# Matrix build of a graph kernel: VectorE's registers loaded for 16 pairs at once, its low comparison made pair by pair between the running sums, and the weights multiplied on ScalarE

### What is the reference?

```python
    for l in range(N_LAYERS):
        msgs = edge_weight[:, None] * h[col]
        pooled = jax.ops.segment_sum(msgs, row, num_segments=N_NODES) + h
        hid = jax.nn.relu(_bn_train(pooled @ W1[l] + b1[l], g1[l], be1[l]))
        rep = hid @ W2[l] + b2[l]
        h = jax.nn.relu(_bn_train(rep, g_out[l], b_out[l]))
```

### What was edited?

The ring of running sums grows from 8 to 32 windows, and registers are loaded for 16 uses at once, not 4. The comparison for 8 uses (128x1600, a tensor_tensor) becomes a tensor_scalar of 128x200 for each use; 12 are made ahead, and then one is issued behind each add. The multiplication by the weights moves from GpSimd (128x1024 for 8 uses) to ScalarE (128x128 with the weight as scale, one for each use). TensorE waits for each use's operands, not for those of a batch. `pick_hi` has 3 sets of 8, not 4.

```diff
-CRING = 8
+CRING = 32
-QUAD = 4
+QUAD = 16
...
-    SETS = 4
+    SETS, LRING, LEADING = 3, 16, 12
...
-        pick_lo = sb("pick_lo", [P, SETS, BATCH, WLO], F32, own)
+        pick_lo = sb("pick_lo", [P, LRING, WLO], F32, own)
...
                     nc.scalar.activation(pick_hi[:, q % SETS, :, :], off[:, q % 2, :, :], ACT.Relu, scale=-1.0,
                                          bias=one[:, 0:1]).then_inc(s_near, 1)
-
-            @block.gpsimd
-            def _(pool):
-                for q in batches:
-                    pool.wait_ge(s_near, q + 1)
-                    at = pick_hi[:, q % SETS, :, :]
-                    of = weight[:, q * BATCH:(q + 1) * BATCH].rearrange("p (u a) -> p u a", a=1).broadcast_to([P, BATCH, P])
-                    nc.gpsimd.tensor_tensor(at, at, of, ALU.mult).then_inc(s_hi, 1)
+                    act.wait_ge(s_near, q + 1)
+                    for i in range(BATCH):
+                        u = q * BATCH + i
+                        nc.scalar.activation(pick_hi[:, q % SETS, i, :], pick_hi[:, q % SETS, i, :], ACT.Copy,
+                                             scale=weight[:, u:u + 1]).then_inc(s_hi, 1)
...
-                    pe.wait_ge(s_hi, u // BATCH + 1)
-                    pe.wait_ge(s_lo, u // BATCH + 1)
+                    pe.wait_ge(s_hi, u + 1)
+                    pe.wait_ge(s_lo, u + 1)
...
-                def mark(q):
-                    if q >= SETS:
-                        dve.wait_ge(s_prod, (q - SETS + 1) * BATCH)
-                    nc.vector.tensor_tensor(pick_lo[:, q % SETS, :, :], columns(lo, q, WLO), numbers(iota_lo, WLO),
+                def mark(u):
+                    if u >= LRING:
+                        dve.wait_ge(s_prod, u - LRING + 1)
+                    nc.vector.tensor_scalar(pick_lo[:, u % LRING, :], iota_lo[:, :], lo[:, u:u + 1], None,
                                             ALU.is_equal).then_inc(s_lo, 1)
 
-                mark(0)
-                mark(1)
+                for u in range(LEADING):
+                    mark(u)
                 for q in range(USES // QUAD):
-                    if q * QUAD % BATCH == 0 and q * QUAD // BATCH + 2 in batches:
-                        mark(q * QUAD // BATCH + 2)
...
                         nc.vector.scalar_tensor_tensor(at, at, same[:, u:u + 1], sums[u % BANKS][:, 0:WLO],
                                                        ALU.mult, ALU.add).then_inc(s_run, 1)
+                        if u + LEADING < USES:
+                            mark(u + LEADING)
```

More of the change, by code:

```diff
@@ L936, in _ @@
                     n, i = u // BATCH % SETS, u % BATCH
-                    pe.wait_ge(s_hi, u // BATCH + 1)
-                    pe.wait_ge(s_lo, u // BATCH + 1)
+                    pe.wait_ge(s_hi, u + 1)
+                    pe.wait_ge(s_lo, u + 1)
                     if u >= BANKS:
                         pe.wait_ge(s_run, u - BANKS + 1)
-                    nc.tensor.matmul(sums[u % BANKS][:, 0:WLO], pick_hi[:, n, i, :], pick_lo[:, n, i, :],
+                    nc.tensor.matmul(sums[u % BANKS][:, 0:WLO], pick_hi[:, n, i, :], pick_lo[:, u % LRING, :],
                                      start=True, stop=True).then_inc(s_prod, 1)
```

### What does the profiler show before the change?

One profiled execution on the slowest core, in us unless ns is written; L12 is line 12 of the kernel. 1 busy time (PEld: TensorE's weight loads), 2 busy tenths in 40 slices (PEclk: granted clock), 3 DMA queues, 4 the chain that ended last, 5 costly groups with the idle time before them and its releaser, 6 DMA issues. The chain is left out here.

```text
span 4706.8 us, 62663 instructions
## 1 busy us (share of the span) xinstructions
PE 3329.4 (71%) x12462; PEld 2054.4 (44%) x12548; DVE 2093.8 (44%) x6114; ACT 1546.5 (33%) x5396; POOL 1612.7 (34%) x1661
## 2 busy tenths in 40 slices
PE   1266666665777777777699999999866666566663
PEld 1244444443455444555445545545533334344432
DVE  3155555555777777777500200200434433533334
ACT  0054444442777777777400200200410000300002
POOL 1322222222333434343100000000067777377774
PEclk9676666666877888787799999999877776777676
DMA  3211111111222222222143243243033333233332
GB/s 90 44 35 47 47 46 46 47 46 61 58 57 55 59 57 58 58 56 56 63 156 123 99 145 121 95 145 125 18 106 105 104 105 105 74 105 104 104 105 89
DMA packets 237699, 378.74 MB, mean 80 GB/s; under 512 B 58124, under 2 KB 152438, under 8 KB 237174
## 3 DMA queue, kind: packets, MB, share of 16 engines
q0 software_dynamic: 72208, 190.78, 14.4%
q1 hardware_dynamic: 157283, 186.11, 12.2%
q10 hardware_dynamic: 8064, 0.23, 0.1%
HBM read 321.99 MB, written 54.99 MB: 80 GB/s over the span
## 5 line engine op out<-in xcount | busy, mean ns | idle before, releaser
L522 PE MATMUL total_g<-gathered_sums,select_sums 128*128 128x256 f32 x1856 | 733.0, 551 | 450.1 <-DVE select_sums L534 164.3
L507 POOL DMA_INDIRECT gathered_sums<-node_table,slot_node_sums x928 | 880.5, 949 | 363.8 <-issue 261.4
L1069 PE MATMUL dense<-adj_tiles,acc 128*128 128x512 f32 (+1 forms) x2100 | 810.8, 548 | 8.8 <-DMA adj_tiles<-adjacency 8.8
L941 PE MATMUL adj<-pick_lo,pick_hi 128*128 128x200 f32 x1632 | 574.2, 496 | 316.8 <-DVE run L974 294.6
L522 PEld LDWEIGHTS total_g<-gathered_sums,select_sums 128*128 128x128 f32 x1856 | 462.7, 271 | 719.7 <-issue 344.8
L1425 POOL DMA_INDIRECT gathered<-z_table,slot_node x464 | 445.3, 960 | 695.2 <-ACT slot_node L1432 615.6
L941 PEld LDWEIGHTS adj<-pick_lo,pick_hi 128*128 128x128 f32 x1632 | 372.5, 268 | 518.5 <-issue 465.4
L1069 PEld LDWEIGHTS dense<-adj_tiles,acc 128*128 128x128 f32 x2100 | 399.6, 191 | 414.9 <-issue 288.1
L1531 PE MATMUL total<-gathered,select 128*128 128x261 f32 x928 | 367.0, 534 | 254.5 <-ACT gathered L1468 247.2
L974 DVE SCALAR_TENSOR_TENSOR run<-run,same_window,adj 128x200 f32 x816 | 344.7, 422 | 374.0 <-PE adj L941 159.0
L547 DVE TENSOR_TENSOR acc<-total_g,acc 128x256 f32 x464 | 197.3, 425 | 657.6 <-PE total_g L522 653.6
(11 more groups left out here) (244 smaller groups left out, 3732.3 us busy)
## 6 DMA issues: line engine op xcount, KB each, us to landing
adj_tiles<-adjacency SPq DMA_DIRECT2D x60, 1280.0 KB, 5.7
adj_tiles<-adjacency SPq DMA_DIRECT2D x45, 960.0 KB, 4.9
adjacency<-run SPq DMA_DIRECT2D x400, 100.0 KB, 1.6
gathered_sums<-node_table,slot_node_sums POOLq DMA_INDIRECT x928, 2.7
gathered<-z_table,slot_node POOLq DMA_INDIRECT x464, 2.8
z_table<-big POOLq DMA_DIRECT2D x5, 667.5 KB, 8.2
node_table<-big SPq DMA_DIRECT2D x5, 640.0 KB
node_table<-acc SPq DMA_DIRECT2D x5, 640.0 KB
```

Of the source, the lines that this page charges most:

```text
L507: pool.indirect_dma_start(gathered[:, r, j, 0:D], None, node_d, bass.IndirectOffsetOnAxis(ap=slot_node[:, r, j:j + 1], axis=0)).then_inc(s ...
L522: last = nc.tensor.matmul(total[g][:, 0:D], select[:, r, j, :], gathered[:, r, j, 0:D], start=b == 0, stop=b == BPG - 1)
L941: nc.tensor.matmul(sums[u % BANKS][:, 0:WLO], pick_hi[:, n, i, :], pick_lo[:, n, i, :], start=True, stop=True).then_inc(s_prod, 1)
L1069: last = nc.tensor.matmul(sums[(j % 2) * KC + f][:, 0:n], acc[:, t, f * P:(f + 1) * P], a_buf[:, k % ABUF, t % TSET, 0:n], start=t == 0, s ...
```

### How fast was the old version?

| | before |
|---|---|
| median of 3 runs | 4709.39 us |
| profiled execution | 4708.4 us |
| its span | 4706.8 us |
| granted TensorE clock, mean of the span | 0.788 |
| VectorE add into `run`, 128x200 | 816 times, 422 ns each |
| VectorE comparison `pick_lo`, 128x1600 | 102 times, 1829 ns each |
| ScalarE `off`, 128x128 | 816 times, 249.4 us busy |
| ScalarE `pick_hi`, 128x1024 | 102 times, 1147 ns each |
| GpSimd weights, 128x1024 | 102 times, 1905 ns each |
| VectorE busy from 251 to 1148 us | 522.76 of 897 us |
| TensorE matmul busy in that stretch | 574.19 us |
| ScalarE busy in that stretch | 365.75 us |
| TensorE clock granted in that stretch | 0.64 to 0.68 |

### What was predicted before the run?

VectorE's adds and register loads were taken to bind the build: 16 x 0.68 + 4.2 = 15.1 us per 16 uses, 770 against 875 us, 105 us less, taken as 112 with product waits; 4597 us, between 4560 and 4655.

### Did it help?

The edit saved 1.4% of the run time.

The changed kernel takes 4642.24 us (median of 4 runs, 4637.59 to 4646.35) against 4710.26 us for the kernel before, measured beside it: 68 us less, a ratio of 0.9855 with a 95% interval from 0.9838 to 0.9872. That is inside the range that was forecast, but 45 us above the forecast time of 4597 us.

The account below looks back on a forecast made before the run.

Parts of the forecast that it names:

- VectorE's adds and register loads bind the build: Matrix build: VectorE's order of adds and register loads sets its time, 1.07 us a use before, 0.94 us after.
- The cost of a load: VectorE's register work per 16 uses: two loads and 17 numbers, 4.2 us instead of 6.9 us.
- Two terms of the 4.2 us: Register work per 16 uses: 0.66 us for the two load instructions, and 17 numbers at 0.21 us each.
- The same reckoning: Build before the change, reckoned from 17.1 us per 16 uses on VectorE: 875 us.
- the gain of the build: Matrix build: 770 us after the change against 875 us before, some 105 us less.
- The comparison between the adds: VectorE: one comparison of 200 columns, 0.25 us, runs mostly in the 0.21 us between adds; add distance becomes 0.68 us.
- The way in which the kernel would have become slower: VectorE: comparison adds to the gap, 0.93 us a use, 19.1 us per 16, kernel near 4800 us; slower at all: 0.04.
- Gains from waits on products: Build: finer waits of TensorE may give back time lost waiting on products, raising the gain from 105 to 112 us.
- ScalarE doesn't bind: ScalarE with the added weights: 6.3 us for 8 uses, 12.6 us for 16, below VectorE's 15.1 us.
- Clearing the longer ring: Clearing of a ring four times as long: costs about 1 us.

### Why was the prediction right in direction and 45 us too low?

**What brought the gain.** The cause of the 68 us is that VectorE's registers are loaded 51 times instead of 204. In the kernel before with only this changed (and the ring of sums enlarged to hold 16 windows) the time was 4647 us (ratio 0.9847, against 0.9855 for the full change). In the changed kernel with only this undone it was that of the kernel before (ratio 0.9999). The distance between two adds with a load between them was 2.44 us for 4 numbers, 3.82 us for 8 and 6.63 us for 16, so a load costs about 1.04 us whatever it holds, and 0.35 us for each number. An add without a load takes 0.635 us; one load less thus saves 1.04 - 0.635 = 0.4 us, and 153 less save 62 us of the 71 us by which the adds came closer together. The rest is spread: adds inside a group were 0.642 us apart before and 0.634 us after, some 5 us, and the numbers of the first load, 16 and not 4, are prepared ahead of the first add, some 4 us.

**VectorE's adds and register loads bind the build: right.** Before, they took 887 us from first to last, after, 817 us. Without any register load on VectorE, and with the places in the ring fixed, the stage took 593 us and the kernel 4426 us (it stores zeros and leaves the matrix uncomputed).

**The cost of a load, the step that failed.** The prediction put the register work for 16 uses at 4.2 us, and 16 uses at 15.1 us with it. Measured were 15 x 0.634 us and one distance of 6.63 us, 16.1 us, so the build took 817 us where 770 us were reckoned. Two terms of the 4.2 us were too small. First, the load instruction was taken as 0.34 us whatever it loads, but it takes 0.31 us for 1 number, 0.34 us for 4, 0.60 us for 8 and 1.10 us for 16: 0.76 us too little. Second, a number was taken as 0.21 us and is 0.275 us of the sequencer, for 17 numbers 1.1 us too little. The 0.21 us came from subtracting a whole add spacing of 0.64 us from the distance of 2.37 us, as if the register work began after the last add's spacing. It begins within 0.1 us of the start of the last add, in the kernel before at 707.3 us for an add that started at 707.26 us:

```profile
L457 DVEq TENSOR_LOAD <-slot_of_use x1: 349/349/349, 707.3 to 707.3; - x1
```

The rows of the register operations and checks, with their first and last starts in one such stretch, had the right figure.

The same reckoning gave 875 us for the kernel before, where 887 us were measured: it took the shortest usual distance across a load, 2.37 us, and the mean was 2.44 us. So the gain of the build was reckoned as 105 us and was 71 us, which is 34 of the 45 us. Another 7 us are what the prediction added for waits on products, and the last 3 to 4 us lie behind the build.

**The comparison between the adds: right, and cheaper than forecast.** It was to lengthen the spacing from 0.64 to 0.68 us. It takes 0.32 us, more than the estimated 0.25 us, but 0.34 us of the add and 0.29 us until the next add contain it, and the spacing stayed at 0.634 us. This gave back 0.7 us of the 1.9 us by which the two terms were short in 16 uses; 0.2 us more came back, net: the load lies beneath the last add, and some distances are longer than the usual 6.45 us. The way in which the kernel would have become slower, the comparison added to the spacing, did not occur. Nor did the split bring anything: the batch comparison lay beneath the register work before, and two of them still fit there (3.55 us inside a distance of 6.48 us).

**Gains from waits on products: hardly any.** The prediction added 7 us for them without a row that gives them. With the comparison per use and the weights on ScalarE but loads for 4 uses, the adds took 888.5 us, as before. With loads for 16 uses these two parts made 6 us of difference (822.4 us without them, 816.6 us with them), which one profile of each does not establish.

**ScalarE doesn't bind: right.** The forecast was 6.3 us for 8 uses, and 5.85 us were measured in the kernel without register loads, where ScalarE does bind; in the changed kernel TensorE waited for it once, ahead of the first add.

**Clearing the longer ring: mis-sized, without effect.** The forecast was a cost of about 1 us; it took 4.0 us more (5.43 against 1.43 us), and the first add still started 1.5 us earlier.

**What the prediction did not see.** It treated the weights' move to ScalarE as a mere load on ScalarE. But with the comparison per use kept and the weights put back on GpSimd the kernel took 4713 us (ratio 0.9984 to the kernel before), and the adds 883 us, 67 us more than in the changed kernel. A comparison that begins while GpSimd multiplies lasts until GpSimd is done, 1.55 to 2.04 us instead of 0.32 us. This happened 52 times and moved the adds around it apart by 68 us in all. So two parts that bring next to nothing by themselves belong together: the comparison may stand between the adds only because GpSimd is idle. Where the comparisons stayed in batches beneath the register loads, GpSimd was the one that waited (3.18 us instead of 1.90 us), which cost nothing.

### What carries over to other kernels?

Price a register load from the sequencer's own rows, in three parts (the load instruction by its number of values, each value, the hand-over), and count it from the start of the last instruction before it, not from its end. Merging loads saves only the fixed part; the numbers must be prepared all the same, and here the stage would still be 224 us shorter without them. Before a VectorE instruction is moved out of the shadow of something longer, look at what GpSimd does at its new place.

### What did the runs show of the hardware?

- A register load of VectorE took 0.31, 0.34, 0.60 and 1.10 us for 1, 4, 8 and 16 numbers, 0.063 us for each further number from 4 on.
- An add whose place is in a register could follow the one before after 0.635 us, with or without a comparison of 0.32 us between them. With fixed places, and comparisons between, it was 0.57 us in most cases.
- A VectorE comparison of 128x200 beside a GpSimd multiplication of two SBUF operands ended only with it: 1.63 us (tensor_scalar) and 1.71 us (tensor_tensor with two operands in SBUF) instead of 0.32 and 0.36 us. The add with one operand in PSUM wasn't touched, 0.42 us. In the other order, a GpSimd multiplication that began during a VectorE tensor_tensor of 128x1600 took 3.18 us instead of 1.90 us and ended 1.75 us after it. The Trainium skill, page "SBUF — State Buffer", section "SBUF: two separate sides", says that a port pair is an exclusive lock between GpSimd and a VectorE instruction that runs in a two-port mode or has two SBUF inputs, held for the whole instruction. These traces agree for the tensor_scalar, the tensor_tensor and the add, if the tensor_scalar is taken to run in the two-port mode, which no run here shows by itself.
